# Attention and mixture of experts on one core: the mixture in the attention's block and buffers, and another order of the steps

## What was changed

The mixture no longer has its own block. Its five queues are appended to those of `attend`, and its buffers lie in those which the attention has given up: tile weights and slots in `v`, intermediate results in `probs`, result rows in `q_set` and `k_set`, its banks in the attention's, its routing buffers in the attention's. `v` has room for eleven slot buffers. Waits that the block's end had made needless are written out. DVE copies the weights of the first three tiles ahead of the last sums, and ACT does one SiLU of one column ahead of the last `turned`.

In PE's step the first unit comes before the second half of the context, except in each eighth step. Four of the 16 front slots come before unit 0, and the others each a place earlier in number; ACT normalises batch 3 behind the four. SP waits for group 0's operands before it stores batch 1's parts.

```diff
-QRING = 12
+QRING = 11
+AHEAD = 4
@@ build
             attend(nc, t, k)
-        mix(nc, t, k)
@@ in_lead(n)
-    found = [(FRONT[n // 2 % len(FRONT)], FIRST + n // 2 // len(FRONT))] if n % 2 else []
+    def fronts(first, last):
+        return [(FRONT[i % len(FRONT)], FIRST + i // len(FRONT)) for i in range(first, last)]
+
+    if n < 0:
+        return fronts(0, AHEAD)
+    i = AHEAD + n // 2
+    found = fronts(i, i + 1) if n % 2 and i < len(FRONT) * (B - FIRST) else []
@@ score_slots
-    order = [what for n in range(HALF_UNITS + LEAD) for what in in_lead(n)]
+    order = [what for n in range(-1, HALF_UNITS + LEAD) for what in in_lead(n)]
@@ attend
+        old = Steps()
+        old.probs, old.ps_max, old.ps_scores, old.ps_ctx = probs, ps_max, ps_scores, ps_ctx
+        old.v_ready, old.max_taken, old.slot_taken = v_ready, max_taken, slot_taken
+        mixed = mixture(nc, ctx, t, k, r, old)
+        silu_table = sb("silu_table", [P, 1])
@@ attend, sync
+            sp.wait_ge(set_in[0], 16 * LOADS)
             store_parts(sp, k, 1)
...
+            mixed.sync(sp)
@@ attend, gpsimd
             norm_ctx(CHUNKS - 1)
+            mixed.gpsimd(pool)
@@ attend, tensor, step(s)
                     scores(s + 1, 3)
+                if first is not None and s % NT < NT - 1:
+                    max_scores(first)
                 add_ctx(s, 1)
-                if first is not None:
+                if first is not None and s % NT == NT - 1:
                     max_scores(first)
@@ attend, tensor
-            for n in range(HALF_UNITS + LEAD):
-                max_scores(n)
+            for n in range(-1, HALF_UNITS + LEAD):
+                if n >= 0:
+                    max_scores(n)
                 for what, number in in_lead(n):
...
             turn_ctx(CHUNKS - 1)
+            mixed.tensor(pe)
@@ attend, scalar
-            for n in range(2):
-                norm_rows_of(act, k, B - 1, n, k["later_rows"][1]).then_inc(later_xn_ready, 1)
-            for n in range(HALF_UNITS + LEAD):
+            for n in range(-1, HALF_UNITS + LEAD):
                 for what, number in in_lead(n):
...
+                if n == -1:
+                    for half in range(2):
+                        norm_rows_of(act, k, B - 1, half, k["later_rows"][1]).then_inc(later_xn_ready, 1)
...
             for s in range(ALL_STEPS):
                 step(s)
+            act.activation(silu_table[:], k["rb1"][:], ACT.Silu)
             copy_turned(CHUNKS - 1)
+            mixed.scalar(act)
@@ attend, vector
                 step(s)
+            e = mixed.weights_ahead(dve)
             invert_sums(CHUNKS - 1)
+            mixed.vector(dve, e)
@@ mix(nc, t, k) -> mixture(nc, ctx, t, k, r, old); only what differs
-        w_tile = [sb(f"w_tile{i}", [P, W_END]) for i in range(WRING)]
-        slots_in = [sb(f"slots_in{i}", [P, SLOT_W]) for i in range(QRING)]
-        slots_t = [sb(f"slots_t{i}", [P, P]) for i in range(2)]
-        hid = [sb(f"hid{i}", [P, HC, P]) for i in range(2)]
-        y = [sb(f"y{i}", [P, D]) for i in range(YRING)]
-        rows = [[sb(f"rows{i}_{n}", [P, NT, D]) for n in range(2)] for i in range(EARLY)]
-        ps_t = [psum(f"ps_slots_t{i}", [P, BANK]) for i in range(2)]
...
-        r = route_buffers(k["routing"], sb, "_mix")
+    room = k["v"][:].rearrange("p g t f -> p (g t f)")
+    w_tile = [room[:, i * W_END:(i + 1) * W_END] for i in range(WRING)]
+    room = room[:, WRING * W_END:]
+    slots_in = [room[:, i * SLOT_W:(i + 1) * SLOT_W] for i in range(QRING)]
+    room = old.probs[:].rearrange("p s h n -> p (s h n)")
+    slots_t = [room[:, i * P:(i + 1) * P] for i in range(2)]
+    hid = [room[:, (1 + i) * BANK:(2 + i) * BANK].rearrange("p (c n) -> p c n", c=HC) for i in range(2)]
+    y = [room[:, 3 * BANK + i * D:3 * BANK + (i + 1) * D] for i in range(YRING)]
+    rows = [[each[i][:]... for each in (k["q_set"], k["k_set"])] for i in range(EARLY)]
+    ps_t = [old.ps_max[0][:, i * BANK:(i + 1) * BANK] for i in range(2)]
+    ps_up = [old.ps_max[1][:, i * BANK:(i + 1) * BANK] for i in range(2)]
+    ps_down = [old.ps_scores[i][:] for i in range(2)]
+    ps_r = [old.ps_scores[2][:], old.ps_ctx[:]]
@@ its sync, scalar, vector and tensor
+        sp.wait_ge(old.v_ready, NG)
         sp.wait_ge(r.tiles_ready, 2)
...
+                if what == "proj0":
+                    act.wait_ge(r.x1_ready, LATE)
+                if what == "counts":
+                    act.wait_ge(r.slot_ready, LATE)
...
+    def weights_ahead(dve):
+        dve.wait_ge(old.v_ready, NG)
+        dve.wait_ge(r.tiles_ready, 2)
+        dve.wait_ge(k["weights_in"], 16 * (2 + 2 * NE))
+        for n in range(WRING - 1):
+            copy_w(dve, n, expert(dve, n))
+        return expert(dve, WRING - 1)
...
+                dve.wait_ge(r.x2_ready, LATE)
                 late.gate(LATE)
...
+                dve.wait_ge(r.slot_ready, LATE)
                 dve.wait_ge(route_taken, ROUTE.index("logits1") + 1)
...
+            if what == "ctx0":
+                pe.wait_ge(r.ctx_ready, CHUNKS)
...
+        pe.wait_ge(old.max_taken, ALL_UNITS)
+        pe.wait_ge(old.slot_taken, SLOT["turned", CHUNKS - 1] + 1)
         pe.wait_ge(r.tiles_ready, 2)
```

More of the change, by code:

```diff
@@ L1875, in _, with store_out @@
+                for n in range(2):
+                    sp.dma_start(rows[b % EARLY][n][:, part], y_rows[n, b, :, part]).then_inc(rows_in[b % EARLY][half], 16)
+        def store_out(b):
             for half in range(2):
                 part = slice(half * NT // 2, (half + 1) * NT // 2)
-                weigh(EARLY - 1, 0, part)
-                weigh(EARLY - 1, 1, part)
-                add_choices(EARLY - 1, part)
-                gate_sum(EARLY - 1, part)
-                add_to_x(EARLY - 1, part, 1)
@@ new lines, in store_out @@
+                sp.wait_ge(out_ready, 2 * b + half + 1)
+                sp.dma_start(out[b, :, part], k["x"][:, b, part]).then_inc(out_stored, 16)
+        sp.wait_ge(old.v_ready, NG)
+        sp.wait_ge(r.tiles_ready, 2)
+        sp.wait_ge(r.scattered, scattered_by(EARLY - 1, 1))
+        for n in range(ALL_TILES):
+            if n == TILES[0]:
+                sp.wait_ge(r.tiles_ready, 4)
+                sp.wait_ge(r.scattered, scattered_by(LATE, 1))
+            load(n)
+            if n == TILES[0] + 12:
+                for i, sent in y_sent(TILES[0]):
+                    sp.wait_ge(y_out[i], sent)
+                for b in range(EARLY):
+                    load_rows(b)
@@ new lines, in sync, with gpsimd, send @@
+        store_out(0)
+        store_out(1)
+        for i, sent in y_sent(ALL_TILES):
+            sp.wait_ge(y_out[i], sent)
+        load_rows(LATE)
+        store_out(2)
+        store_out(LATE)
+        sp.wait_ge(out_stored, 16 * 2 * B)
+    def gpsimd(pool):
+        route = route_on_pool(pool, k, r)
+        def send(n):
+            pool.wait_ge(slots_loaded[n % QRING], 16 * (n // QRING + 1))
+            pool.wait_ge(y_ready, n + 1)
+            to = slots_in[n % QRING][:].bitcast(I32)[:, D:]
+            pool.indirect_dma_start(k["y_rows"], bass.IndirectOffsetOnAxis(to, axis=0),
+                                    y[n % YRING][:], None, bounds_check=Y_ROWS - 1,
+                                    oob_is_err=False).then_inc(y_out[n % YRING], 16)
+        for n in range(ALL_TILES):
+            send(n)
+            if n == 6:
+                route.scale(LATE)
+            for choice, at in enumerate((24, 30)):
+                if n == at:
+                    route.destinations(LATE, choice)
+                if at <= n < at + NT // 2:
+                    route.scatter(LATE, choice, (2 * (n - at), 2 * (n - at) + 1))
+        for half in range(2):
+            part = slice(half * NT // 2, (half + 1) * NT // 2)
+            pool.wait_ge(rows_in[LATE % EARLY][half], 16 * 2 * (LATE // EARLY + 1))
+            if half == 0:
+                pool.wait_ge(gated_ready, 2)
+            second = rows[LATE % EARLY][1][:, part]
+            pool.tensor_tensor(second, second, gated_weight[1][:, part], ALU.mult).then_inc(second_ready, 1)
@@ new lines, in scalar, with turned_rows, hidden @@
+    def scalar(act):
+        route = route_on_act(act, k, r, own_silu=True)
+        def turned_rows(n):
+            act.wait_ge(slots_turned, n + 1)
+            act.copy(slots_t[n % 2][:], ps_t[n % 2][:, 0:P]).then_inc(slots_t_ready, 1)
+        def hidden(n):
+            act.wait_ge(up_ready, n + 1)
+            for c in range(HC):
+                ins = act.activation(hid[n % 2][:, c, :], ps_up[n % 2][:, c * P:(c + 1) * P], ACT.Silu,
+                                     bias=w_tile[n % WRING][:, W_B1 + c:W_B1 + c + 1])
+            ins.then_inc(hid_ready, 1)
+        turned_rows(0)
+        turned_rows(1)
+        hidden(0)
+        for n in range(ALL_TILES):
+            if n + 2 < ALL_TILES:
+                turned_rows(n + 2)
+            if n + 1 < ALL_TILES:
+                hidden(n + 1)
+            for what in route_in_mix(n):
```

(16 more changed lines are left out.)

492 lines of the change are left out of this document (204 added, 288 removed).

## What the kernel has to compute

```python
h = layernorm(x) * (1 + ca) + sa
q, k, v = h @ Wq.T, h @ Wk.T, h @ Wv.T            # 16 heads of 8, rotary on q and k
x = x + ga * (softmax(q k^T / sqrt(8)) v) @ Wo.T
h = layernorm(x) * (1 + cb) + sb
logits = silu(h @ rw1 + rb1) @ rw2 + rb2          # 8 experts, the best 2 of each token
y = h + sum over the 2 of w_e * (silu(h @ we1[e] + be1[e]) @ we2[e] + be2[e])
x = x + gb * y
```

## The kernel as it stood

| | |
|---|---|
| median of 3 runs | 954.84 us (954.60 to 954.97) |
| profiled execution | 959.0 us, its span 957.1 us |
| mean granted TensorE clock | 0.959 |
| busy in the span: PE, DVE, ACT, POOL | 91%, 79%, 79%, 42% |
| maxima on DVE | 512 of 1218 ns, 598.6 us |
| exps on ACT | 1024 of 596 ns, 553.8 us |

### One profiled run, no edit

One profiled execution on the slowest core, in us unless ns is written; L12 is line 12 of the kernel. 1 busy time (PEld: TensorE's weight loads), 2 busy tenths in 40 slices (PEclk: granted clock), 3 DMA queues, 4 the chain that ended last, 5 costly groups with the idle time before them and its releaser, 6 DMA issues. The chain is left out here.

```text
span 957.1 us, 22103 instructions
## 1 busy us (share of the span) xinstructions
PE 866.6 (91%) x7998; PEld 398.4 (42%) x7998; DVE 756.0 (79%) x1039; ACT 757.5 (79%) x1638; POOL 401.8 (42%) x679
## 2 busy tenths in 40 slices
PE   6588999999999999999999999998999689898991
PEld 3222333333332333333323333332332289898991
DVE  7895999999989889998988899899784046632386
ACT  6624999999998888999889899988989666665660
POOL 8756146310012730640373054036404436577573
PEclk8776999999999999999999999999999989999996
DMA  5623343324131000450101011010000022223553
GB/s 143 250 114 133 151 167 151 135 83 152 35 118 35 2 35 18 145 152 2 34 2 35 2 53 60 2 35 3 2 2 17 30 63 64 59 66 90 137 143 92
DMA packets 60394, 72.06 MB, mean 75 GB/s; under 512 B 9949, under 2 KB 42212, under 8 KB 60288
## 3 DMA queue, kind: packets, MB, share of 16 engines
q1 hardware_dynamic: 55456, 61.82, 19.6%
q0 software_dynamic: 4544, 8.44, 2.7%
q10 hardware_dynamic: 288, 0.40, 0.1%
HBM read 30.08 MB, written 41.06 MB: 74 GB/s over the span
## 5 line engine op out<-in xcount | busy, mean ns | idle before, releaser
L1079 DVE TENSOR_REDUCE half_max<-ps_max 128x2 f32<-128x1024 f32 x512 | 598.6, 1218 | 69.4 <-PE ps_max L840 68.7
L984 ACT ACTIVATE probs<-ps_scores 128x512 f32<-128x512 f32 x1024 | 553.8, 596 | 55.1 <-PE ps_scores L861 41.1
L876 PE MATMUL ps_ctx<-probs,v_grp 128*32 128x256 f32 x4096 | 328.7, 393 | 12.7 <-ACT probs L984 11.4
L840 PE MATMUL ps_max<-k_set,q_set 48*128 48x512 bf16 x1024 | 203.2, 393 | 22.4 <-DVE half_max L1079 10.5
L861 PE MATMUL ps_scores<-q_set,k_set 51*128 51x512 bf16 x1024 | 206.2, 385 | 2.4 <-ACT probs L984 1.5
L876 PEld LDWEIGHTS ps_ctx<-probs,v_grp 128*32 128x32 f32 x4096 | 80.8, 108 | 140.6 <-issue 72.6
L861 PEld LDWEIGHTS ps_scores<-q_set,k_set 51*128 51x128 bf16 x1024 | 73.2, 93 | 135.4 <-ACT probs L984 97.3
L1730 ACT ACTIVATE hid<-ps_up,w_tile 128x128 f32<-128x128 f32 x312 | 89.2, 368 | 48.6 <-PE ps_up L1897 48.5
L840 PEld LDWEIGHTS ps_max<-k_set,q_set 48*128 48x128 bf16 x1024 | 49.5, 94 | 177.4 <-issue 85.7
L1698 POOL DMA_INDIRECT y_rows<-y,slots_in x78 | 89.8, 1151 | 67.0 <-DVE y L1767 52.0
L720 POOL CAST max_parts<-row_max 128x16 bf16<-128x16 f32 x32 | 6.3, 196 | 245.2 <-DVE row_max L1087 244.9
(11 more groups left out here) (221 smaller groups left out, 657.2 us busy)
## 6 DMA issues: line engine op xcount, KB each, us to landing
slots<-zero_rows SPq DMA_DIRECT2D x43, 387.0 KB, 4.9
q_terms<-parts SPq DMA_DIRECT2D x24, 256.0 KB, 2.6
k_terms<-parts SPq DMA_DIRECT2D x24, 256.0 KB, 3.5
q_set<-q_terms SPq DMA_DIRECT2D x32, 192.0 KB
k_set<-k_terms SPq DMA_DIRECT2D x32, 192.0 KB
slots_in<-slots SPq DMA_DIRECT2D x78, 64.5 KB, 1.9
rows<-y_rows SPq DMA_DIRECT2D x16, 256.0 KB, 4.6
q_set<-max_rows SPq DMA_DIRECT2D x128, 3.0 KB
```

The lines of the kernel that those rows point to most:

```text
L840: ins = pe.matmul(ps_max[n % 2][:, r * BANK:(r + 1) * BANK], q_set[g % SETS][rows, u, tile * P:(tile + 1) * P], k_set[g % SETS][rows, u, c ...
L876: ins = pe.matmul(ps_ctx[32 * head:32 * head + 32, columns], v_grp[g % 2][:, tile, head, :], probs[:, s % RING, head, columns], start=tile ...
L984: act.activation(probs[:, s % RING, place, :], ps_scores[n % BANKS_S][:], ACT.Exp, scale=float(HD) ** -0.5).then_inc(slot_taken, 1)
L1079: dve.reduce_max(half_max[tile // HT % 2][:, c, 2 * u:2 * u + 2, tile % HT], ps_max[n % 2][:].rearrange("p (r n) -> p r n", r=2), axis=AX. ...
```

## Timing with the edit

The kernel now needs 2.2% less time.

The changed kernel takes 934.11 us (median of 4 runs, 932.94 to 935.22), the kernel before 954.89 us beside it (954.6 to 954.97): a ratio of 0.9777, 95% interval 0.9761 to 0.9793, or 20.8 us less. In a later group of runs, among the experiments, it took 935.02 against 955.97: 0.9786, 0.9756 to 0.9816. The forecast was 933.2 us, in a range of 924 to 946.

A forecast was written before the change was run, and what follows sets the result against it. No engine alone bounds the loop; PE, DVE and ACT wait in turn. Terms -18 - 1.4 - 7.4 + 5.2 = -21.6 us take the profiled 959.0 to 937.4; less 4.2 for the median, 933.2 us, range 924 to 946.

The forecast's parts named there:

- The order of the steps: Loop: the first maximum ahead of the second context half in seven of eight steps, -18 us (0 to -28).
- Rival 1: Loop: ACT sets the pace, so the loop gives only 0 to 5 us; 946 to 951 us, chance 0.13.
- Rival 2: All of PE's waits go and the loop starts at full clock: -28 for the loop, about 920 us, chance 0.10.
- rival 3: Loop: slower, the early maximum blocks in-order PE where DVE is late and ACT runs dry; about 977 us, chance 0.04.
- The batches: Loop: each of three batches with routing gives 4.7 of its 7.4 us of PE waits, 14 us for three.
- Four slots ahead: Lead before the loop: maxima start 2.4 us later, exp table load runs before the scores; -1.4 us (+2.5 to -5).
- No block of its own: Handover from attention to mixture: up matmuls at 762.2 instead of 769.6, -7.4 us (-8.7 to -3).
- the bound of -8.7: Handover from attention to mixture: the largest gain allowed, if the clock is held at 2.4 GHz.
- Eleven slots: Mixture's ring: loads wait for the send eleven tiles back, not twelve; +5.2 us (0 to +8).
- tile-68 part of 1.9: Mixture: tile 67 waits for the send at 897.69, not 895.79, before tile 68 is loaded; another 1.90 us.
- the clock's 1.4: Mixture: longer gaps may drop the clock for some us, 1.4 us in all.
- the 1.9 near 865: Mixture: PE's three waits on loads near 865 come a tile earlier, PE one tile later behind them; 1.90 us.

The follow-up runs named there:

- a_every_step: The changed kernel with the maximum ahead of the second context half in every step, the eighth too: 941.24 us, ratio 0.984.
- b_act_extra: The kernel before with one more unused ScalarE copy in the sixth of every eight steps: 954.41 us in one run, plain stretch 19.73 us.
- b_order: The kernel before with only the new order of steps: 942.79 us, ratio 0.9851.
- a_best: The changed kernel with a twelfth slot and the expert weights loaded one expert per group of steps (groups 8 to 15): 925.99 us, ratio 0.9686.
- b_ahead: The kernel before with only four slots ahead of the first maximum (and SP's wait for set 0): 954.77 us, ratio 0.9966.
- b_ring11: The kernel before with only the ring cut from twelve slots to eleven: 961.46 us, ratio 1.0041.
- a_block_only: The changed kernel with the old step order, no slots ahead and a twelfth slot, leaving the mixture without its own block: 946.90 us, ratio 0.9885.

## Afterwards

### Why the prediction was nearly right, step by step

The time fell within 0.1% of the forecast, but that closeness is luck: the terms erred in both directions. The loop gave 5.6 us less than forecast; the exit, 2.7 us, wasn't in the sum, the head gave more, and the eleven slots cost less.

**The order of the steps: -18 forecast, -12.4 here and -12.6 alone.** The mechanism was right: the maxima come sooner, PE's waits for DVE are gone from the plain stretch, and the gain belongs to this edit. The step that failed is "PE alone then needs 19.73 - 0.71 = 19.02 us". It took the wait for DVE out and held all the rest of PE's time fixed. In the trace after, a stretch is 8 steps at 2.22, the two turns (0.58 and 0.16), and two waits for ACT, 0.52 behind the copy of `ctx_t` and 0.29 behind the negated maxima (both counted start to start beyond the plain distance, the first being the row with 0.45 above): 17.76 + 0.74 + 0.81 = 19.31. Counted in the same way these two waits were 0.37 and 0.14 before, and 17.76 + 0.74 + 0.51 + 0.71 = 19.72. They grew by 0.30 when PE came sooner to the same place, and 19.02 + 0.30 is the 19.30 of the trace to within rounding. Of each 0.71 us of waits for DVE that went, 0.28 came back as waits for ACT. a_every_step shows the same exchange once more, 0.22 for 0.22.

**Rival 1** (ACT sets the pace) had the right engine behind the wrong mechanism. If ACT's total were the limit, b_act_extra would have grown by 0.3 and b_order gained 0 to 5; neither happened. ACT is late at two places in eight steps, and has time again by the sixth. Rival 2's 28 us in the loop and rival 3's blocked PE are seen in no run.

**The batches.** I gave a routed batch 4.7 us. The first went from 171.31 to 168.65, 2.7 less, the second gave 3.7 and the third, with the loop's end, 3.0. Part of what the first lacks is a wait in its last stretch that the forecast had not priced: SP issues 18 weight transfers (4.5 MB in all, the first 2 MB) ahead of the negated rows of group 8, and in the trace after a single one of the issues takes 6.48 us. The rows come late, and PE waits 0.5 us before and 1.6 after. This wait varies from run to run: over all fourteen traces it is 0 (a_best, without the cause) to 2.6, 0.2 to 2.4 with the old order and 0.3 to 2.6 with the new one. That a faster loop loses more by it isn't shown.

**Four slots ahead: -1.4 forecast, -2.7 alone.** The table load moved to 73.73 and the first exp from 86.70 to 81.73, 5 us sooner and not 1.4. The step that failed is that the lead's last maximum is issued "at about the same time as now": it stood at 83.28 and stands at 80.66, though the first one comes 0.6 us later. The clock has a part in it: from 44 to 52 us it was 0.50 and is 1.00. PE is busy with the slots from 40.02 on, while before it idled 8.90 us and began at 1.2 GHz. From 48 to 52 us all eight traces with slots ahead have 1.00, and all six without them 0.50. The bound of -5 was for a loop that starts at 2.4 GHz; that did not come, the clock is at 0.50 from 80 to 88 us, and the head of this trace is 5.3 us shorter all the same. The same head gain of some 3 to 4 us comes with b_order (105.08) as with b_ahead (104.88), and both together give no more: 103.0 to 105.2 in seven traces, against 106.3 to 110.1 in five with neither. That would explain why the four parts sum to 24.1 and the whole gives 20.9, if the difference is real. With b_order the clock stays at 1.00 from 70 to 75 us; that the order caused this, ahead of the first step that it touches, isn't shown, since it is so in b_ring11 too.

**No block of its own: -7.4 forecast; -7.5 at the start and -2.7 at the end.** The handover is right to 0.1 us and by its own steps: the second load, and ACT's copy of `turned` behind the table load. The activation runs at 741.95, 0.01 us behind the end of the load at 741.94, so nothing like the further drain of 1.38 us that the Trainium skill (ScalarE: Activation LUTs, What ACT_TABLE_LOAD costs) adds to each switch; going by the row was right. Three weight copies ran at 728.10 to 730.45, beside two scatters:

```profile
728.10 0.50 DVE L1768 COPY v<-w_all 128x644 f32 x1 [0.88 <-issue]
728.85 0.50 DVE L1768 COPY v<-w_all 128x644 f32 x1 [0.25 <-issue]
...
728.38 1.16 POOL L1363 DMA_INDIRECT slots<-h,slot  x1 [0.28 <-POOL h L1357]
729.85 0.96 POOL L1363 DMA_INDIRECT slots<-h,slot  x1 [0.30 <-issue]
```

One scatter took 1.16 us instead of the usual 0.96, the other 0.96, with the third copy (729.95 to 730.45) inside it. But the first scatter of each eight is longer anyway: this same one took 1.07 us in the six traces where no copy runs beside it, and 1.15 or 1.16 in the eight with copies. The lock-out of GpSimd by copies on DVE, from the Trainium skill (SBUF — State Buffer, Who interferes with whom), is thus at most 0.09 us here, not the 1.5 us that I had worked out from it.

What the forecast missed is the exit at the end. In six traces with the mixture's own block the span ends 5.4 to 6.7 us behind the last DVE instruction, with 2.8 to 4.2 us of waiting by SP in it; in eight without it 2.7 us. I read the chain of waits up to the last store and stopped there; the wait was in the table of SP's waits all along. It is POOL's DRAIN: 9.1 to 9.6 us in the six traces, where it ends last and the span 0.2 us behind it, and 5.0 to 5.5 in the eight, where SP's comes later. The exit from `attend` that the change took away had one too, of 4.47 us (760.05 to 764.52), and SP read its first tile number 0.3 us behind its end; POOL's last work there ended at 760.5. So 4.0 of the ten empty us at the seam were this DRAIN. Why it takes as long as it does, and less without the block, is open. The first mixture tiles run at the lower clock, which the bound of -8.7 assumed away, but they did so before as well: behind the first slot transpose 6.8 us are at the lower level in the trace after and 4.7 in that of before, and the eleventh transpose stands 1.2 us later against the first. Over the other traces it is 3.4 to 6.8 us without the block and 4.8 to 6.0 with it, so this loss doesn't belong to the change.

**Eleven slots: +5.2 forecast; 3.9 and 4.0 in medians, 3.1 in profiles.** The tile-68 part of 1.9 was 1.1; the clock's 1.4, for which no row stood, was 1.5; the 1.9 near 865 did not come, and this is the step that failed. There the waits only moved one tile sooner. I take the sends behind them to be spaced by the scatters and not by the ring; that reading has no run of its own.

**Profile and median.** The forecast subtracted the 4.2 us by which the profiled execution of before exceeded its median. The one after lies 0.9 us below its median. So the profiles differ by 25.7 us and the medians by 20.8; the first has a head of 110.11 us, the latest of the five with that order of the lead. The terms of the forecast summed to -21.6, four short of what the two profiles show and 0.8 more than the medians do. How much of these four us belongs to the change and how much to a slow profile of before can't be told from one pair.

### What to carry to other kernels

In a ring of engines that wait for one another, a wait taken away at one engine is not all yours: price what the engine that comes sooner then waits for, at each place where it has an extra task. An instruction added away from such a place tells cheaply whether an engine's total or one place sets the pace. A block has an exit, and the program has one behind its last store: read the waits past that store too, and look at each engine's DRAIN, since the view can name another engine than the one that comes last.

### What the runs showed that I had not expected

- With the mixture in a block of its own the program's exit costs 2.8 to 4.2 us behind the last store, until POOL's DRAIN of 9.1 to 9.6 us ends; without it 0.2, with a DRAIN of 5.0 to 5.5.
- 0.3 us of work more, on ACT or on DVE, changed the length of plain stretches by 0.00 to 0.02 us; on DVE it made two of the stretches with routing 0.19 us longer.
- The head of nearly the same code (a_block_only has SP's wait for set 0 in it) ended between 106.3 and 110.1 us. The granted clock from 70 to 75 us was 0.50, 0.50, 0.57, 0.66 and 1.00 in the profiles whose first `ctx_t` copy stood at 110.11, 109.47, 108.34, 106.30 and 107.45: it goes with the two late ones, not with the order of the others.
- A pause of 2.4 us of PE in the mixture was followed by 3.4 us at the lower clock level (b_ring11, from the two window means above); one of 2.51 us in the kernel after by none (1.00 from 890 to 900 us). Which it will be I can't tell from these traces.
